# Queries of a gated attention layer built from gated tokens, with the gate rows spread over the partitions by DMA

## The chip, the cores and the metric

One core of one Trainium2 chip runs the whole program. The metric is the device time of one execution in microseconds. Three runs of the kernel before took 1526.23, 1521.68 and 1521.11 us; the median is 1521.68.

## The reference, cut to what matters

Eight sequences of 512 tokens with 128 features pass through two layers. Layer 0 (an RWKV-like scan plus attention over routed tokens) and the state part of layer 1 are left out here, since the change does not alter what they compute. What the change touches is the mixture of attention experts in layer 1:

```python
x: (b, 512, 128); H = 8 heads, E = 5 experts, DH = 64
ss = sigmoid(x @ Ws).reshape(b, t, H, E);  sd = sigmoid(x @ Wd).reshape(b, t, H, E)
ss_g = ss * topk_mask(ss, 3);              sd_g = sd * topk_mask(sd, 3)
q5 = (x @ Wq).reshape(b, t, H, E, DH)      # keys and values likewise from Wkv
q = einsum('bthed,bthe->bhtd', q5, sd_g)   # one gate per token, head and expert
k = einsum('bthed,bthe->bhtd', k5, ss_g);  v = einsum('bthed,bthe->bhtd', v5, ss_g)
attn = softmax(einsum('bhid,bhjd->bhij', q * scale, k))
```

Everything is float32. Because a gate is one number for a token, a head and an expert, q can be made in two ways: gate the projected row (kernel before), or gate the token first and sum over the experts in the projection (kernel after).

## The kernel before, in words

Each engine runs its own list of stages, and semaphores tie the lists together. Layer 1 of sequence i and layer 0 of sequence i+1 are interleaved: `l1_slots` gives the stages of layer 1 in order, and `PLAN` says, for each engine, before which position of that order a stage of layer 0 stands. Position 0 is `emb`, positions 1 to 5 are chunks 0 to 4, position 6 is `state`, and chunk k from 5 on is position k+2. `FIRST` orders layer 0 of the first sequence.

**The chunks.** 60 chunks for each sequence (`l1_chunk`): four token tiles, times keys, queries and values, times five experts, in this order. TensorE (L1239) multiplies the turned tokens `x2T` (128 features by 128 tokens) by one expert's weights for all heads into one PSUM bank of a ring of four. VectorE (L1704) takes the bank one slot later and multiplies it by the gates `sg`. For keys and values, expert 0 is written into the sum, and GpSimd (L765) adds the other four one after the other, from three SBUF buffers; VectorE waits when the adds are three behind. For queries, VectorE adds two of the five gated chunks into their neighbours (L1713), and TensorE turns the remaining three with four 128x128 transposes each (L1253), summing them in a bank, from where ScalarE copies `qT`. Summed keys are turned at L1264.

**Attention** follows in 32 steps (`l1_att`): scores L1277, maximum L1724, exponential L957, transposes L1285, values L1300. The second step needs every add of the chunks.

**Queues.** SyncE issues the DMA in a fixed order. In each sequence it stores v and r of the scan (L622, L624), waits for both stores, loads two pairs of 512 KB each for `vb` and `rb` (L617), loads the next tokens (L605 and L612), and later two more pairs. GpSimd also does the sums of the token mixing (`lerp`, L692) and the products before and after the scan (`kv`, L710; `prod`, L717). VectorE does the scans (L1480). `state` on VectorE ends with a scan over the eight state rows (L1676) and signals `st_ready`.

Of the kernel before, what the change touches and what calls it, by code (L numbers as in the profile page):

```python
# [5 lines left out]
F32 = mybir.dt.float32  # L6
# [30 lines left out]
TAKES = (2, 4)  # L37
TURNED = tuple(e for e in range(E) if e + 1 not in TAKES)
# [8 lines left out]
G_LAG, Q_LAG, S_LAG, K_LAG = 1, 3, 2, 5  # L47
# [3 lines left out]
    "SP": ((0, "vre loadx kwe wsum.0 wsum.1"),),  # L51
    "ACT": ((-4, "tanh"), (1, "lerp vre lerp2 kwe ge"), (12, "gqe"), (15, "gke"), (27, "smalle"),
        (30, "axe.0 axe.1"), (45, "axe.2"), (64, "axe.3"), (72, "exp"), (77, "ptne pte.0"), (80, "oe.0"),
        (83, "pte.1"), (87, "oe.1"), (90, "pte.2"), (94, "oe.2 pte.3"), (97, "yTe"), (100, "oe.3"),
        (111, "xTe gates")),
# [94 lines left out]

def chunk_kind(c):

    return c // (KINDS * E), (KEY, QUERY, VALUE)[c // E % KINDS], c % E
# [114 lines left out]
def layers(nc, x, ddw, mixes, projw, gnw, gnb, qkr, wqn, wkn, wvn, won, nkT, nvT, null_token,  # L268
           winT, winT8, wcat, wg, wg8, bin_, bin8, bg, wout, wout9, wqkv, wsd, wor, out):
    ctx = ExitStack()  # L270
    with ctx:
# [10 lines left out]
        r_d = nc.dram_tensor("r_scratch", (D, T), F32, kind="Internal").ap()  # L282

# [150 lines left out]
        sum_add = ssem("sum_add", 2 * NT * (E - 1)); q_add = ssem("q_add", NT * len(TAKES)); max_done = ssem("max_done", NATT); rden_s = ssem("rden_s", NT)  # L434
        tr_part = ssem("tr_part", NT * (len(TURNED) - 1)); half_add = ssem("half_add", 4 * (NT - 1)); zw_s = ssem("zw_s", NT); pv_done = ssem("pv_done", NATT // 2)
# [21 lines left out]
        for _, s in l1_slots():  # L457
            k = s[1] if len(s) > 1 else None
            if s[0] == "chunk" and k < NCHUNK:
                y_units.append((f"y{k}", "dve", k % 4))  # L460
            if s[0] == "chunk" and 0 <= k - Q_LAG < NCHUNK and chunk_kind(k - Q_LAG)[1:] == (QUERY, E - 1):
                t_units.append((f"q{chunk_kind(k - Q_LAG)[0]}", "act", 0))
# [17 lines left out]
        def q_before(c):  # L480

            return sum(1 for k in range(c) if chunk_kind(k)[1] == QUERY)

        def takes_before(c):

            return sum(1 for k in range(c) if chunk_kind(k)[1] == QUERY and chunk_kind(k)[2] in TAKES)

# [84 lines left out]
        def _(sp):  # L572
# [62 lines left out]

            def l1_store():
# [3 lines left out]
            st = {("l0", "loadx"): l0_loadx, ("l0", "vre"): l0_vre, ("l0", "kwe"): l0_kwe,  # L640
                  ("l0", "wsum"): l0_wsum, ("l1", "store"): l1_store}
# [153 lines left out]
        def _(act):  # L795
# [180 lines left out]
        def _(pe):  # L976
# [256 lines left out]
            def l1_chunk(n):  # L1233
                if n < NCHUNK:
# [579 lines left out]
```

## Time and profile before

| what | value |
|---|---|
| median of 3 runs | 1521.68 us |
| the profiled execution, its own time | 1526.17 us |
| its span, first to last instruction | 1524.3 us |
| mean granted TensorE clock | 0.975 |
| TensorE matmul busy | 1390.7 us, 91% |
| VectorE busy | 1178.4 us, 77% |
| GpSimd busy | 838.8 us, 55% |
| ScalarE busy | 554.6 us, 36% |

The profiled execution lies 4.5 us above the median, and 1.9 us of its time lie outside the span. After the first sequence, 171.1 us pass from one sequence to the next. The stretch quoted most below is the one that begins at 862.6 us, where the chunks of one sequence start.

### The profile page before, as it was taken

How to read it: one execution, taken by the hardware profiler on the slowest of the kernel's cores; microseconds unless marked ns; L12 is line 12 of the kernel's file. 1: busy time of each engine (PE TensorE's matmuls, PEld its weight loads, DVE VectorE, ACT ScalarE, POOL GpSimd, SP SyncE). 2: the span in 40 equal slices, each digit the busy share in tenths (PEclk: the TensorE clock that was granted, in tenths of full speed). 3: DMA queues.
4: the chain of work that ended last, by engine and by line, in shares of the span. 5: the costliest groups of instructions: out<-in, count | busy, mean ns of one | idle time of the engine just before them, and what ended most of it. 6: DMA issues, size and time to landing. Idle time of an engine off the chain costs nothing.

```text
span 1524.3 us, 24129 instructions
## 1 busy us (share of the span) xinstructions
PE 1390.7 (91%) x8983; PEld 920.4 (60%) x8983; DVE 1178.4 (77%) x2064; ACT 554.6 (36%) x1230; POOL 838.8 (55%) x590
## 2 busy tenths in 40 slices
PE   4578899999999899999999899999999899998987
PEld 1377555774567555774567555774567555774465
DVE  6847777878877977878877977787878877878743
ACT  1221212642155312642165312642155312640164
POOL 0245276565656575566656575655656576543622
PEclk8689999999999999999999999999999999999999
DMA  9620020203020120203020120203020120200000
GB/s 307 189 66 11 24 61 0 57 12 90 1 56 2 44 58 1 56 12 90 1 56 2 45 57 1 57 12 90 0 57 1 39 63 1 57 1 8 0 2 8
DMA packets 35989, 64.45 MB, mean 42 GB/s; under 512 B 4305, under 2 KB 21922, under 8 KB 35234
## 3 DMA queue, kind: packets, MB, share of 16 engines
q1 hardware_dynamic: 31728, 51.13, 12.7%
q10 hardware_dynamic: 2610, 8.63, 1.6%
q0 software_dynamic: 1536, 3.15, 0.7%
q8 instruction: 73, 1.20, 0.3%
q14 instruction: 42, 0.34, 0.1%
HBM read 52.15 MB, written 10.75 MB: 41 GB/s over the span
## 4 chain that ended last, share of the span: by engine, by line
PE 71%; DVE 18%; issue 4%; ACT 4%; POOL 2%; ACTq 1%; DMA 0%; SPq 0%; DVEq 0%; POOLq 0%
PE bank L1239 23%; PE bank L1277 8%; PE bank L1285 8%; PE bank L1300 7%; DVE vb L1480 3%; PE bank L1126 3%; DVE yg L1746 3%; PE bank L1253 3%; PE bank L1074 2%; PE bank L1197 2%; PE bank L1144 2%; PE bank L1188 2%; PE bank L1177 1%; POOL lp L692 1%; DVE nmax L1724 1%
## 5 line engine op out<-in xcount | busy, mean ns | idle before, releaser
L1239 PE MATMUL bank<-wqkv_s,x2T 128*128 128x512 f32 x960 | 452.1, 600 | 9.4 <-DVE yg L1704 5.8
L1239 PEld LDWEIGHTS bank<-wqkv_s,x2T 128*128 128x128 f32 x960 | 170.4, 191 | 175.6 <-issue 139.0
L1704 DVE TENSOR_TENSOR yg<-bank,sg 128x512 f32<-128x512 f32 x336 | 221.3, 682 | 67.6 <-PE bank L1239 36.3
L1724 DVE TENSOR_REDUCE nmax<-bank 128x1 f32<-128x512 f32 x256 | 169.7, 679 | 103.9 <-PE bank L1277 103.9
L957 ACT ACTIVATE pr<-bank,nmax 128x512 f32<-128x512 f32 x256 | 175.9, 687 | 65.9 <-DVE nmax L1724 64.2
L848 ACT ACTIVATE pt<-bank 128x512 f32<-128x512 f32 x256 | 153.0, 598 | 112.2 <-PE bank L1285 110.2
L765 POOL TENSOR_TENSOR vv<-vv,yg 128x512 f32<-128x512 f32 x88 | 111.4, 1266 | 119.4 <-DVE yg L1704 112.4
L1285 PE MATMUL bank<-ident,pr 128*128 128x128 f32 x1024 | 165.8, 285 | 1.5 <-DVE yg L1746 1.5
L1277 PE MATMUL bank<-kT,qT 64*128 64x256 f32 x1024 | 146.1, 404 | 13.6 <-ACT pr L957 11.1
L1285 PEld LDWEIGHTS bank<-ident,pr 128*128 128x128 f32 x1024 | 109.0, 141 | 76.2 <-issue 57.3
L1300 PE MATMUL bank<-pt,vv 128*64 128x128 f32 x2048 | 140.2, 279 | 7.7 <-ACT pt L848 7.7
L765 POOL TENSOR_TENSOR oo<-oo,yg 128x512 f32<-128x512 f32 x88 | 119.7, 1360 | 42.2 <-DVE yg L1704 33.9
L779 POOL TENSOR_TENSOR yg<-yg 128x640 f32<-128x640 f32 x48 | 73.0, 1542 | 112.8 <-DVE yg L1746 112.8
L1300 PEld LDWEIGHTS bank<-pt,vv 128*64 128x64 f32 x2048 | 109.3, 136 | 30.5 <-issue 19.0
L692 POOL TENSOR_TENSOR lp<-lp,aa 128x512 f32<-128x512 f32 x40 | 53.3, 1348 | 125.9 <-ACT lp L857 125.9
L1277 PEld LDWEIGHTS bank<-kT,qT 64*128 64x128 f32 x1024 | 89.8, 187 | 49.8 <-ACT pr L957 18.9
L1746 DVE TENSOR_TENSOR yg<-bank,winr 128x1280 f32<-128x1280 f32 x64 | 92.4, 1486 | 32.9 <-issue 14.9
L1480 DVE TENSOR_TENSOR_SCAN vb<-dec,vb 128x512 f32<-128x512 f32 x64 | 114.6, 1831 | 0.8 <-POOL vb L710 0.8
L710 POOL TENSOR_TENSOR vb<-vb,kf 128x1024 f32<-128x1024 f32 x32 | 85.0, 2656 | 15.9 <-DMA vb<-v_scratch 15.9
L848 ACT ACTIVATE ax<-bank 128x512 f32<-128x512 f32 x64 | 38.3, 598 | 151.4 <-PE bank L1126 135.6
L848 ACT ACTIVATE kT<-bank 128x512 f32<-128x512 f32 x32 | 19.1, 596 | 197.2 <-PE bank L1264 197.2
L765 POOL TENSOR_TENSOR vv<-vv,pr 128x512 f32<-128x512 f32 x40 | 61.7, 1542 | 51.6 <-DVE pr L1704 48.0
(264 smaller groups left out, 2338.0 us busy)
## 6 DMA issues: line engine op xcount, KB each, us to landing
vb<-v_scratch SPq DMA_DIRECT2D x32, 512.0 KB, 5.9
rb<-r_scratch SPq DMA_DIRECT2D x32, 512.0 KB, 7.3
wqkv_s<-in_wqkv_dram ACTq DMA_DIRECT2D x1, 3840.0 KB, 13.3
xr<-in_x_dram SPq DMA_DIRECT2D x8, 256.0 KB, 10.2
v_scratch<-vb SPq DMA_DIRECT2D x8, 256.0 KB, 2.0
r_scratch<-rb SPq DMA_DIRECT2D x8, 256.0 KB, 2.0
xTp<-xT_scratch SPq DMA_DIRECT2D x8, 256.0 KB, 9.9
out_dram<-x SPq DMA_DIRECT2D x8, 256.0 KB, 2.3
```

The lines of the kernel that those rows point to most:

```text
L710: gp.tensor_tensor(vb[:, q % 2, :, :], vb[:, q % 2, :, :], kf[:, :].unsqueeze(1).broadcast_to((P, 2, T)), ALU.mult).then_inc(kv_done, 1)
L765: gp.tensor_tensor(dst, dst, gated(c), ALU.add).then_inc(sum_add, 1)
L848: act.activation(dst, src, ACT.Copy, scale=scale).then_inc(banks.free_sem(unit), 1)
L957: act.activation(pr[:, a % 4, :], YB.bank(f"s{a}")[:, :], ACT.Exp, bias=nmax[:, a:a + 1], accum_out=den[:, a:a + 1]).then_inc(y_act, 1)
L1239: pe.matmul(bk[:, :], x2T[:, t * P:(t + 1) * P], wqkv_s[:, kind, e, :], start=True, stop=True)\
L1277: mm = pe.matmul(banks[hp][:, ks], qT[rows, c, t * P:(t + 1) * P], kT[rows, c, ks], start=True, stop=True)
L1285: mm = pe.transpose(bk[:, c * P:(c + 1) * P], pr[:, n % 4, c * P:(c + 1) * P], ident[:, :])
L1300: mm = pe.matmul(OBK[hp * DH:(hp + 1) * DH, h // 2 * P:(h // 2 + 1) * P], vv[:, c, k:k + DH], pt[:, (n - 1 + hp) % 4, c, :], start=(c == 0 ...
L1480: dve.tensor_tensor_scan(v1, dec[:, :], v1, 0.0, ALU.mult, ALU.add).then_inc(scan_done, 1)
L1704: dve.tensor_tensor(gated(c).rearrange("p (h d) -> p h d", h=H), YB.bank(f"y{c}")[:, :].rearrange("p (h d) -> p h d", h=H), g5[:, t, 1 if ...
L1724: dve.tensor_reduce(nmax[:, a:a + 1], YB.bank(f"s{a}")[:, :], X, ALU.max, negate=True)\
L1746: dve.tensor_tensor(yg[:, :].rearrange("p (h e d) -> p h e d", h=H, e=E)[:, h4], TB.bank(f"o{t}")[:, :].rearrange("p (h d) -> p h d", h=H) ...
```

## The change

Keys and values stay as they are. Queries are made differently, in 20 steps for each sequence, one for each pair of heads and expert:

- TensorE turns the 40 query gates of the 512 tokens (four transposes at chunk slot 3), ScalarE copies them to SBUF, SyncE stores them in DRAM (80 KB).
- For each step, SyncE loads the two gate rows of the two heads (2 KB each) spread over all 128 partitions: 512 KB into one of five slots. Step j+5 is asked for when TensorE has finished step j.
- VectorE multiplies `x2T` by the slot in place (128x1024, both inputs in SBUF), two or three slots ahead of its use.
- TensorE projects with two matmuls of 64 columns of weights, each moving 512 tokens, and sums the five experts in one bank per pair of heads. The result is already turned; the query transposes and VectorE's query adds are gone.

The chunks are in a new order: 12 key and value chunks first, then blocks of 3 and 2 query steps between groups of 3 or 4 key and value chunks, and 5 value chunks at the end. The last query step is in slot 54. The plan of layer 0 around them is new too. The numbers ahead of the names are positions.

```diff
-G_LAG, Q_LAG, S_LAG, K_LAG = 1, 3, 2, 5
+NSTEP = HP * E
+G_LAG, S_LAG, K_LAG, GT_AT = 1, 2, 5, 3
+NSLOT = 5
 PLAN = {
-    "SP": ((0, "vre loadx kwe wsum.0 wsum.1"),),
+    "SP": ((5, "vre kwe"), (33, "loadx"), (45, "wsum.0 wsum.1")),
...
-    "POOL": ((-19, "gath dd lerp"), (6, "lerp2"), (9, "kwe"), (21, "kv.0"), (24, "kv.1"),
-        (67, "prod.0 prod.1 norm kv.2"), (83, "kv.3"), (84, "prod.2 prod.3"), (96, "gnsq gn3 base")),
-    "PE": ((-5, "dd"), (6, "vr"), (10, "kw"), (13, "g"), (15, "gq"), (17, "gk"), (20, "small"), (30, "ax.0"),
-        (33, "s.0"), (40, "ax.1"), (41, "s.1"), (50, "ax.2"), (56, "s.2"), (63, "ax.3"), (66, "s.3"),
-        (72, "wsum.0"), (74, "wsum.1"), (77, "ptn"), ...
+    "POOL": ((-19, "gath dd lerp"), (8, "lerp2"), (12, "kwe"), (21, "kv.0"), (32, "kv.1"), (56, "prod.0"),
+        (67, "prod.1 norm kv.2 kv.3"), (84, "prod.2 prod.3"), (96, "gnsq gn3 base")),
+    "PE": ((-5, "dd"), (5, "vr"), (13, "kw"), (15, "g"), (19, "gq"), (22, "gk"), (27, "small"), (32, "ax.0"),
+        (34, "s.0"), (36, "ax.1"), (38, "s.1"), (48, "ax.2"), (49, "s.2"), (62, "ax.3"), (63, "s.3 wsum.0"),
+        (73, "wsum.1"), (77, "ptn"), ...
...
+KV_ORDER = ((KEY, 0), (KEY, 1), (VALUE, 0), (KEY, 2), (VALUE, 1), (KEY, 3), (VALUE, 2), (VALUE, 3))
+Q_BLOCKS = ((12, 3), (15, 2), (18, 3), (21, 2), (25, 3), (28, 2), (32, 3), (35, 2))
...
+        def slot_of(j):
+            k = j % NSLOT
+            if k == NSLOT - 1:
+                return pr[:, 0:2, :].rearrange("p a b -> p (a b)")
+            return pt[:, 2 * k:2 * k + 2, :, :].rearrange("p a b c -> p (a b c)") if k < 2 else yg[:, (k - 2) * 2 * T:(k - 1) * 2 * T]
...
+            def gates_in(j):
+                c, e = divmod(j, E)
+                two = gt_d[now[0]].rearrange("(c j e) t -> c e j t", j=2, e=E)[c, e]
+                sp.dma_start(slot_of(j).rearrange("p (j t) -> p j t", j=2), two.unsqueeze(0).broadcast_to((P, 2, T)))\
+                  .then_inc(gx_in[j % NSLOT], 16)
+            def l1_chunk(n):                                   # SyncE
+                if n == GT_AT:
+                    sp.wait_ge(*YB.was_read("gt"))
+                    sp.dma_start(gt_d[now[0]], gT).then_inc(gt_sent, 16)
+                    sp.wait_ge(gt_sent, at(gt_sent) + 16)
+                    for j in range(NSLOT):
...
+                        if j == NSLOT - 1:
+                            sp.wait_ge(st_ready, at(st_ready) + 1)
+                        gates_in(j)
+                if n < NCHUNK and chunk_kind(n)[1] == QUERY and step_of(n) + NSLOT < NSTEP:
+                    sp.wait_ge(*step_done(step_of(n)))
+                    gates_in(step_of(n) + NSLOT)
...
+                if n == GT_AT:                                 # TensorE
+                    bk = open_(YB, "gt")
+                    pe.wait_ge(gates_ready, at(gates_ready) + 2)
+                    for t in range(NT):
+                        mm = pe.transpose(bk[0:H * E, t * P:(t + 1) * P], g4[:, t, 1, :], ident[:, :])
...
-                c = n - Q_LAG
-                if 0 <= c < NCHUNK and chunk_kind(c)[1] == QUERY and chunk_kind(c)[2] in TURNED:
...
-                    for p_ in range(HP):
-                        mm = pe.matmul(bk[:, p_ * P:(p_ + 1) * P], src[:, p_ * P:(p_ + 1) * P], ident[:, :],
-                                       is_transpose=True, start=(e == TURNED[0] and p_ == 0), stop=(e == E - 1),
+                if n < NCHUNK and chunk_kind(n)[1] == QUERY:
+                    pe.wait_ge(qx_mul, at(qx_mul) + j + 1)
+                    for hp in range(2):
+                        h = 2 * c + hp
+                        mm = pe.matmul(bk[hp * DH:(hp + 1) * DH, :], wqkv_s[:, QUERY, e, h * DH:(h + 1) * DH],
+                                       slot_of(j)[:, hp * T:(hp + 1) * T], start=(e == 0), stop=(e == E - 1))
...
             def l1_chunk(n):                                   # VectorE
+                for j in MADE_AT.get(n, ()):
...
+                    dve.wait_ge(gx_in[j % NSLOT], at(gx_in[j % NSLOT]) + 16 * (j // NSLOT + 1))
+                    xg2 = slot_of(j).rearrange("p (j t) -> p j t", j=2)
+                    dve.tensor_tensor(xg2, x2T[:, :].unsqueeze(1).broadcast_to((P, 2, T)), xg2, ALU.mult)\
+                       .then_inc(qx_mul, 1)
...
-                if kind == QUERY and e in TAKES:
...
-                    dve.tensor_tensor(gated(c), gated(c), gated(c - 1), ALU.add).then_inc(q_add, 1)
```

## Rows read from the trace of the kernel before

**Rows 1.** Windows, one sequence: length; busy PE, PEld, DVE, ACT, POOL; clock, DMA share, GB/s.

```profile
862.60:1033.70 171.10, 162.90 (x1061) 107.18 (x1060) 139.04 (x228) 67.28 (x150) 105.08 (x72) 1.00 0.13 35
```

**Rows 2.** The same columns, for the stretch of chunks.

```profile
862.60:940.20 77.60, 74.26 (x285) 39.38 (x283) 63.27 (x88) 14.29 (x25) 51.04 (x36) 1.00 0.16 44
865.70:945.40 79.70, 76.36 (x313) 41.99 (x312) 62.89 (x87) 15.04 (x29) 54.89 (x40) 1.00 0.15 40
```

**Rows 3.** Durations over the whole span: min, median, max ns.

```profile
L710 POOL TENSOR_TENSOR vb<-vb,kf x32: 2338/2366/3291, 61.5 to 1315.7; 128x1024 f32<-128x1024 f32 x32
L1713 DVE TENSOR_TENSOR yg<-yg x64: 691/693/1662, 189.5 to 1437.7; 128x512 f32<-128x512 f32 x64
```

**Rows 4.** VectorE and GpSimd in order of time, where their SBUF work meets.

```profile
896.04 1.29 DVE L1713 TENSOR_TENSOR yg<-yg 128x512 f32<-128x512 f32 x1
914.00 0.69 DVE L1713 TENSOR_TENSOR yg<-yg 128x512 f32<-128x512 f32 x1
```

```profile
895.51 1.27 POOL L765 TENSOR_TENSOR oo<-oo,pr 128x512 f32<-128x512 f32 x1
914.09 1.73 POOL L765 TENSOR_TENSOR oo<-oo,yg 128x512 f32<-128x512 f32 x1
```

**Rows 5.** GpSimd by line and form, 865.7 to 945.4 us: busy, mean ns, idle before.

```profile
L765 POOL TENSOR_TENSOR vv<-vv,yg 128x512 f32<-128x512 f32 x11 | 13.9, 1267 | 14.4 <-DVE yg L1704 13.6
L717 POOL TENSOR_TENSOR vb<-vb,rb 128x1024 f32<-128x1024 f32 x1 | 2.4, 2355 | 0.0
```

**Rows 6.** VectorE by line and form, whole span: busy, mean ns, idle before.

```profile
L1704 DVE TENSOR_TENSOR yg<-bank,sg 128x512 f32<-128x512 f32 x336 | 221.3, 682 | 67.6 <-PE bank L1239 36.3 <-PE bank L1253 27.5 <-POOL oo L765 2.1
L1508 DVE TENSOR_TENSOR sel<-sel,hmax 128x1024 f32<-128x1024 f32 x16 | 19.4, 1217 | 0.0
```

**Rows 7.** TensorE in order of time: start, length, line.

```profile
808.81 1.03 PE L1177 MATMUL bank<-M_s,xk 128*64 128x512 f32 x4
809.77 0.66 PE L1285 MATMUL bank<-ident,pr 128*128 128x128 f32 x4
...
895.90 0.60 PE L1253 MATMUL bank<-ident,yg 128*128 128x128 f32 x4
896.34 1.02 PE L1239 MATMUL bank<-wqkv_s,x2T 128*128 128x512 f32 x2
897.20 0.60 PE L1264 MATMUL bank<-ident,oo 128*128 128x128 f32 x4
```

**Rows 8.** TensorE's layer-0 projections, 862.6 to 940.2 us: busy, mean ns, idle before.

```profile
L1074 PE MATMUL bank<-lp,projw_s 128*128 128x512 f32 x8 | 4.4, 637 | 2.9 <-ACT kf L848 1.3 <-POOL lp L692 0.9 <-ACT vb L848 0.7
```

**Rows 9.** GpSimd's first and last chunk adds of the last sequence, in order of time.

```profile
1380.63 2.68 POOL L765 TENSOR_TENSOR oo<-oo,yg 128x512 f32<-128x512 f32 x2 [18.52 <-DVE yg L1704]
...
1443.47 2.67 POOL L765 TENSOR_TENSOR vv<-vv,yg 128x512 f32<-128x512 f32 x2 [1.07 <-DVE yg L1704]
```

**Rows 10.** SyncE's issues and the end of state, in order of time.

```profile
868.96 0.33 SPq L622 DMA_DIRECT2D v_scratch<-vb  x1
872.79 0.52 SPq L617 DMA_DIRECT2D vb<-v_scratch  x1
```

```profile
870.85 1.32 DVE L1676 TENSOR_TENSOR_SCAN zst<-xn,pr 8x512 f32<-8x512 f32 x1
```

**Rows 11.** Single DMA issues after 872.7 us: size, us from issue to landing.

```profile
vb<-v_scratch SPq DMA_DIRECT2D x1, 512.0 KB, 4.9
rb<-r_scratch SPq DMA_DIRECT2D x1, 512.0 KB, 7.9
...
vb<-v_scratch SPq DMA_DIRECT2D x1, 512.0 KB, 9.3
...
rb<-r_scratch SPq DMA_DIRECT2D x1, 512.0 KB, 10.7
```

More of the change, by code:

```diff
@@ L36 @@
 SCALE = DH ** -0.5
-TAKES = (2, 4)
-TURNED = tuple(e for e in range(E) if e + 1 not in TAKES)
 NCHUNK = NT * KINDS * E
@@ L148, in was_read, with chunks, ring_place, step_of @@
         return self._read(self._unit(name, back))
-def chunk_kind(c):
-    return c // (KINDS * E), (KEY, QUERY, VALUE)[c // E % KINDS], c % E
+KV_ORDER = ((KEY, 0), (KEY, 1), (VALUE, 0), (KEY, 2), (VALUE, 1), (KEY, 3), (VALUE, 2), (VALUE, 3))
+Q_BLOCKS = ((12, 3), (15, 2), (18, 3), (21, 2), (25, 3), (28, 2), (32, 3), (35, 2))
+def chunks():
+    kv = [(t, kind, e) for kind, t in KV_ORDER for e in range(E)]
+    out, made, j = [], {}, 0
+    for k, c in enumerate(kv):
+        for n in [n for at, n in Q_BLOCKS if at == k]:
+            for i in range(n):
+                made.setdefault(len(out) - n, []).append(j)
+                out.append((j // E, QUERY, j % E))
+                j += 1
+        out.append(c)
+    assert j == NSTEP
+    return out, made
+CHUNKS, MADE_AT = chunks()
+def chunk_kind(c):
+    return CHUNKS[c]
+def ring_place(c):
+    n = sum(1 for k in range(c) if CHUNKS[k][1] != QUERY)
+    return n + 1 if n >= GT_AT else n
+def step_of(c):
+    return CHUNKS[c][0] * E + CHUNKS[c][2]
+LAST_ON_O = max(c for c in range(NCHUNK) if CHUNKS[c][1] != QUERY and ring_place(c) % 4 == 2)
 def l0_slots():
@@ L459, in layers @@
             if s[0] == "chunk" and k < NCHUNK:
[L460 to L462 removed]
+                if k == GT_AT:
+                    y_units.append(("gt", "act", GT_AT % 4))
+                if chunk_kind(k)[1] != QUERY:
+                    y_units.append((f"y{k}", "dve", ring_place(k) % 4))
+                if chunk_kind(k)[1:] == (QUERY, E - 1):
+                    t_units.append((f"q{chunk_kind(k)[0]}", "act", 0))
             if s[0] == "chunk" and 0 <= k - K_LAG < NCHUNK and chunk_kind(k - K_LAG)[1:] == (KEY, E - 1):
@@ L478, in layers, with step_done @@
         OBK = bank[4]
[L480 to L486, printed above, removed]
+        def step_done(j):
+            c, e = divmod(j, E)
+            return TB.filled(f"q{c}") if e == E - 1 else (tr_part, at(tr_part) + c * (E - 1) + e + 1)
+        def slot_of(j):
[3 more added lines that the diff above has]
+            return pt[:, 2 * k:2 * k + 2, :, :].rearrange("p a b c -> p (a b c)") if k < 2 else yg[:, (k - 2) * 2 * T:(k - 1) * 2 * T]
         def adds_before(c):
@@ L640, in _ @@
             st = {("l0", "loadx"): l0_loadx, ("l0", "vre"): l0_vre, ("l0", "kwe"): l0_kwe,
-                  ("l0", "wsum"): l0_wsum, ("l1", "store"): l1_store}
+                  ("l0", "wsum"): l0_wsum, ("l1", "chunk"): l1_chunk, ("l1", "store"): l1_store}
             run({**st, ("p", "st"): p_st_, ("p", "xn0"): p_xn0}, first_stages("SP"))
@@ L929, in l1_chunk @@
             def l1_chunk(n):
-                for kind, u, lag in ((QUERY, "q", Q_LAG), (KEY, "k", K_LAG)):
+                if n == GT_AT:
+                    copy("gt", YB, gT, YB.bank("gt")[0:H * E, :])
+                for kind, u, lag in ((QUERY, "q", 0), (KEY, "k", K_LAG)):
                     c = n - lag
@@ L934, in l1_chunk @@
                         ts = slice(t * P, (t + 1) * P)
-                        turned = TB.bank(f"{u}{t}")[:, :].rearrange("p (c n) -> p c n", c=HP)
-                        copy(f"{u}{t}", TB, (qT if kind == QUERY else kT)[:, :, ts], turned)
+                        if kind == QUERY:
+                            copy(f"q{t}", TB, qT[:, t, :], TB.bank(f"q{t}")[:, :])
+                        else:
+                            copy(f"k{t}", TB, kT[:, :, ts], TB.bank(f"k{t}")[:, :].rearrange("p (c n) -> p c n", c=HP))
             def l1_att(a):
@@ L1589, in l0_ln @@
                     dve.wait_ge(st_ready, at(st_ready))
+                    dve.wait_ge(gt_sent, at(gt_sent))
                 for t in range(NT):
@@ L1686, in l1_chunk @@
                     dve.wait_ge(gates_ready, at(gates_ready) + 2)
-                if kind == QUERY:
-                    old = [k for k in range(c) if chunk_kind(k)[1] == QUERY]
-                    if len(old) >= 3:
-                        ot, _, oe = chunk_kind(old[-3])
-                        if oe == E - 1:
-                            dve.wait_ge(*TB.filled(f"q{ot}"))
-                        elif oe in TURNED:
-                            dve.wait_ge(tr_part, at(tr_part) + sum(1 for k in old[:-2] if chunk_kind(k)[2] in TURNED[:-1]))
-                        else:
-                            dve.wait_ge(q_add, at(q_add) + takes_before(old[-3]) + 1 + (oe in TAKES))
-                elif e == 0:
+                if e == 0:
                     if kind == KEY and t >= 2:
```

55 lines of the change are left out of this document (27 added, 28 removed), and 18 rows, old and new, of the table PLAN.

## The prediction

> **What bounds the kernel now.** I read the windows by sequence first. In a sequence of 171.1 us TensorE is busy for 162.9 us, VectorE for 139.0 and GpSimd for 105.1 [rows 1]. The windows over the chunks say the same: 74.3 of 77.6 us on TensorE, 63.3 on VectorE, 51.0 on GpSimd [rows 2]. TensorE is the bound, and work taken from it is worth its full time as long as nothing else fills up. Then I read the engines in order of time, to see what two of them share. A query add of VectorE, which has both inputs in SBUF, takes 0.69 us in the median and up to 1.66 us [rows 3]. The order of time shows why: one that began at 896.04 while a GpSimd add ran until 896.78 ended at 897.33, 0.55 us after it; and a GpSimd add that began 0.09 us after such a VectorE add took 1.73 us in place of 1.27 [rows 4, 5]. So these two kinds of work run one after the other. The gating of chunks, with one input in PSUM, does not do this: its mean is 0.68 us [rows 6]. I call what they share the port; its load has to be added up. The Trainium skill, in "SBUF — State Buffer", section "Who interferes with whom", says that a VectorE instruction with two SBUF inputs and a GpSimd instruction that reads SBUF fully block each other. By that rule the change trades TensorE time for the time of a lock, which speaks against it; the trace agrees, with the 0.55 us above.
>
> **TensorE, for one sequence.** A chunk costs 0.86 us from start to start, four transposes 0.44 us [rows 7]. Removed: 20 query chunks, 17.2 us, and 12 groups of transposes, 5.3 us. Added: 20 pairs of 64-column matmuls. The nearest row is such a pair of layer 0, L1177, with 0.96 us from its start to the next instruction [rows 7]; its four records are two matmuls that run side by side. In a block of two or three pairs the start-up should be paid once, so between 0.86 and 0.96 us; I take 0.92, or 18.4 us. One group of gate transposes adds 0.44 us. The net is -3.7 us. The new places of the layer-0 projections give them more time: they leave TensorE idle for 2.9 us now [rows 8]. I count half, -1.5 us. TensorE alone would go down by 5.2 us for a sequence.
>
> **VectorE.** Removed: 20 gatings, whose starts lie about 0.62 us apart when back to back (the overlap of the 0.68 us rows), 12.4 us, and 8 adds, 5.5 us without waits. Added: 20 products of 128x1024 from SBUF. The nearest row has this shape and both inputs in SBUF: 1.22 us [rows 6], 24.4 us. The net is +6.5 us, on top of 63.3 busy in 77.6 [rows 2]. That alone fits.
>
> **The port, over the 79.7 us from the first layer-0 sum to the last chunk add [rows 2].** GpSimd's own demand: 32 chunk adds and 5 layer-0 sums at 1.27 us, 47.0 us [rows 5]; two `kv` products at 2.37, 4.7 us [rows 3]; and `prod.0`, 2.4 us [rows 5], which the new plan moves into this stretch, since it stands at position 56 and stood at 67. That makes 54.1 us. VectorE's 20 products hold the port for between 1.1 us each (twice the 0.55 us that a 512-wide add still needed once it had it [rows 4]) and 1.22 us [rows 6]; I take 1.15, 23.0 us. Scans and `state` cost some 3 us, an estimate from the 3.3 us by which GpSimd's busy time (54.9) exceeds its 51.7 us without `prod.0` [rows 2]. The sum is 80.1 us of exclusive work in a stretch that has 79.7. Before, the same count is 51.7 + 8 x 0.6 + 3 = 59.5 us, 75%. So the port takes TensorE's place as the bound. It can't be full: VectorE works in order and can make a product only two or three slots ahead, GpSimd may lag by three adds, and while TensorE does layer 0 both run dry. Ends: full, 80.1 us (+0.4 for a sequence), and 88% full, 91.0 us (+11.3). I take 94%, 85.2 us, **+5.5 us**, the middle, since GpSimd alone is held up even now in dense stretches only by its own chain of adds.
>
> The last sequence has no layer 0 beside it. Its adds run from 1380.63 to 1446.14 us, 65.5 us [rows 9]; the port would need 40.6 + 23.0 + 1, or 64.6 us, at 94% 68.7: +3.2 us. In the attention steps little changes: `wsum.0` (eight transposes, 0.9 us by [rows 7]) leaves them for the chunks' end, where TensorE waits anyway, -0.9 us for each of seven sequences.
>
> **SyncE and the DMA queue.** All DMAs of SyncE land in the order of issue: four loads of 512 KB issued one behind the other took 4.9, 7.9, 9.3 and 10.7 us [rows 11], so each next one lands about 2 to 3 us after the one before. Where the change adds a wait: SyncE now waits at slot 3 for the gate copy, for its store, and for `st_ready`, which came at 872.17; the stores of v and r, issued at 868.96 before, stand behind it [rows 10]. Chain: gates 0 to 4 issued from about 869 to 873 land by about 883; the two stores land about 884; the four pair loads are issued at 884 to 887 and land by about 895; the reload for step 5, ready to go at about 881 when step 0 is done, leaves SyncE only after them, and lands at about 898. VectorE wants it in slot 20, which TensorE reaches at about 894. That is a wait of some 4 us once a sequence, with chunk gating queued behind it on VectorE and the ring of four banks in front of TensorE; later reloads have 8 to 10 slots of over 1 us and are covered. Where the port is the bound the slots come later and part of this wait vanishes; it is within the 94%. The Trainium skill, in "DMA: Bandwidth & Descriptors", section "Anatomy of one DMA — SWDGE (gpsimd) path", fits a DMA as about 2.0 us plus its bytes over 436 GB/s: 3.2 us for 512 KB, an estimate. By that the queue would be empty before step 5's reload is wanted; the rows here show 4.9 us, and they decide.
>
> **Sum.** Seven sequences at +5.5 - 0.9 and the last at +3.2 give +35 us. Against the profiled execution's own 1526.2 us that is 1561; that execution lies 4.5 us above the median, so against the median of 1521.7 it is **1557 us**, +2.3%. About 0.5%, 8 us, is what a measurement of this kernel tells from no change.
>
> **Rivals.**
> - *TensorE stays the bound.* If GpSimd's adds and the products interleave almost without idle port time, or the products hold the port for less than I count, TensorE's -5.2 us come through, 8 times: -42, 1480 us. For it: GpSimd is idle for a third of the stretch now. Against it: the sum of 80 in 79.7 us. It decides where the port needs under about 74 us, 3 us less for each of adds and products. A partial form, -15 to -42, counts here too. Chance 0.27.
> - *The late reload alone.* The port is no bound, but step 5's gates come 4 to 5 us late: -5.2 + 4.6 us for a sequence, 1517 us. Chance 0.12.
> - *Port and reload add up.* +5.5 and +4 for a sequence, 1590 us. For it: VectorE makes up no time after a wait when its port is full. Chance 0.10. It is slower by a mechanism with its place (slot 20, `gx_in` of slot 0) and decides where the reload lands later than VectorE's slot 20.
> - *The change does not do what it says: the two halves of a pair run one after the other.* Then a pair costs 1.72 us, +16 us for a sequence, about 1640 us with the saving of the transposes. L1177 speaks against it [rows 7]. Chance 0.03.
> - *Forecast, the port as the bound*: chance 0.48.
>
> **How the numbers follow.** The forecast's own range, from 80.1 to 91.0 us of port time, is 1521 to 1600 us. The range must also hold most of the faster rival: 1485 to 1598 leaves out 0.03 for serial pairs, the lower part of the first rival, about 0.12, and some of the sum of both waits. Slower by over 0.5%: 0.42 of the forecast's 0.48, plus 0.10, 0.03 and 0.04 of the late reload, 0.59. Faster: 0.25 of the first rival and 0.04 of the second, 0.29. The rest, 0.12, is no change.
>
> **What the profile after would show.** Right: TensorE's busy share falls while its time waiting for VectorE in the chunks grows; the new products have a mean well over 1.22 us, with a minimum near it; GpSimd's chunk adds have a mean over 1.27 us; products plus GpSimd cover nearly all of the chunk stretch; the stretch from one sequence to the next is about 176 us. The pairs should take 0.86 to 0.96 us. A VectorE wait on a DMA once a sequence, near slot 20, shows the reload. Wrong: a sequence near 166 us with TensorE still at 95% in the chunks, or products at 1.22 us throughout, which would mean that they don't meet GpSimd's adds.

## The result, and the profile after

The kernel after takes 1565.72 us (median of 4 runs, 1561.6 to 1567.16), the kernel before beside it on the same chip 1523.95 (4 runs). The ratio is 1.027, with a 95% interval of 1.0247 to 1.0294: slower, as forecast, and 9 us above the forecast of 1557. The profiled execution took 1561.6 us, 35.4 us more than the profiled execution before (1526.17). Engine busy times, from the page of the kernel after:

```profile
PE 1395.9 (89%) x8951; PEld 859.5 (55%) x8951; DVE 1238.2 (79%) x2000; ACT 557.9 (36%) x1238; POOL 950.5 (61%) x590
```

Windows of the kernel after, with the columns of [rows 1]: two whole sequences, then the stretches that answer to [rows 2].

```profile
698.19:877.93 179.74, 167.52 (x1056) 101.27 (x1056) 146.56 (x220) 67.67 (x151) 118.65 (x72) 0.97 0.30 93
877.93:1053.10 175.17, 162.93 (x1056) 99.19 (x1056) 147.12 (x220) 67.66 (x151) 118.56 (x72) 1.00 0.31 95
```

```profile
878.90:960.20 81.30, 73.81 (x281) 31.40 (x279) 70.90 (x80) 14.56 (x26) 64.52 (x35) 1.00 0.55 173
882.10:967.10 85.00, 77.53 (x313) 34.87 (x314) 71.45 (x79) 15.13 (x29) 70.99 (x41) 1.00 0.51 162
```

A sequence at full clock takes 175.2 us in place of 171.1, and TensorE's busy time in it is the same as before, 162.9 us [rows 1]. GpSimd is busy for 13.5 us more, though it does the same 32 adds. The products and GpSimd's adds after, by line and form over the whole span:

```profile
L1759 DVE TENSOR_TENSOR pt<-x2T,pt 128x1024 f32<-128x1024 f32 x64 | 107.2, 1685 | 27.0 <-DMA pt<-gt_scratch 27.0
L1759 DVE TENSOR_TENSOR yg<-x2T,yg 128x1024 f32<-128x1024 f32 x64 | 90.1, 1408 | 0.0
```

```profile
L830 POOL TENSOR_TENSOR vv<-vv,pr 128x512 f32<-128x512 f32 x88 | 149.2, 1695 | 35.0 <-DVE pr L1773 28.0
L830 POOL TENSOR_TENSOR oo<-oo,pr 128x512 f32<-128x512 f32 x80 | 142.5, 1781 | 37.6 <-DVE pr L1773 29.8
```

The products take 1.69 and 1.41 us in the mean, not 1.22 [rows 6], and the adds 1.70 and 1.78, not 1.27 [rows 5]. So far the profile looks like the forecast. The same lines show the late reload: 27.0 us of waits on `pt<-gt_scratch`. In order of time, SyncE, then VectorE, then TensorE, at that place:

```profile
890.17 0.47 SPq L664 DMA_DIRECT2D v_scratch<-vb  x1
...
897.02 0.52 SPq L659 DMA_DIRECT2D vb<-v_scratch  x1
...
900.45 2.17 SPq L681 DMA_DIRECT2D pt<-gt_scratch  x2
```

```profile
911.57 3.12 DVE L1759 TENSOR_TENSOR pt<-x2T,pt 128x1024 f32<-128x1024 f32 x2 [3.96 <-DMA pt<-gt_scratch]
```

```profile
733.95 2.69 PE L1325 MATMUL bank<-pt,wqkv_s 128*64 128x512 f32 x8 [2.25 <-DVE pt L1759]
...
913.70 2.12 PE L1325 MATMUL bank<-pt,wqkv_s 128*64 128x512 f32 x8 [2.25 <-DVE pt L1759]
```

The reload leaves SyncE at 900.45, behind the stores, their wait and the pair loads, and the product starts at 911.57 after 3.96 us of waiting. TensorE waits for 2.25 us. Two sequences have this same wait, at 733.95 and 913.70, and something follows it in the first one only. Windows there:

```profile
730.00:735.00 5.00, 2.75 (x10) 0.62 (x9) 3.39 (x3) 0.00 (x0) 2.72 (x2) 1.00 1.00 369
735.00:740.00 5.00, 5.00 (x31) 3.47 (x32) 2.27 (x3) 0.00 (x0) 1.26 (x1) 0.54 0.63 219
740.00:745.00 5.00, 5.00 (x8) 1.62 (x7) 3.21 (x6) 0.24 (x1) 2.51 (x2) 0.50 0.35 103
```

The granted clock falls to half, 1.2 GHz. That sequence took 179.7 us, the other 175.2. Six sequences with layer 0 beside them lie between two output stores. Two of them have this, at 4.6 us each; a third, from 346.32 us, has a shorter piece at half clock and takes 176.9 us; the other three run at full clock, with a wait of 2.07 or 2.25 us at the same place. The last sequence, without layer 0 beside it, takes 149.0 us between the stores in place of 144.5.

### The profile page after: what moved, and what is told of

The parts are those of the page before. It is cut to its first block, busy times and chain, and to the rows that moved or that the text cites. A ratio compares the mean times of both kernels' runs of the same rounds, so it can differ in the third digit from the quotient of the medians.

```text
span 1559.8 us, 24071 instructions
## 1 busy us (share of the span) xinstructions
PE 1395.9 (89%) x8951; PEld 859.5 (55%) x8951; DVE 1238.2 (79%) x2000; ACT 557.9 (36%) x1238; POOL 950.5 (61%) x590
## 4 chain that ended last, share of the span: by engine, by line
PE 63%; DVE 16%; DMA 7%; ACT 4%; issue 4%; POOL 3%; SPq 1%; ACTq 1%; DVEq 0%; POOLq 0%
PE bank L1315 10%; PE bank L1349 8%; PE bank L1357 8%; PE bank L1372 8%; PE bank L1325 6%; DMA pt<-gt_scratch 5%; PE bank L1195 4%; PE bank L1257 2%; DVE yg L1809 2%; PE bank L1202 2%; POOL oo L830 2%; PE bank L1246 2%; PE bank L1266 2%; DMA r_scratch<-rb 2%; DVE vb L1552 1%
## 5 line engine op out<-in xcount | busy, mean ns | idle before, releaser
L1315 PE MATMUL bank<-wqkv_s,x2T 128*128 128x512 f32 x640 | 313.1, 614 | 10.2 <-DVE yg L1773 6.5
L1315 PEld LDWEIGHTS bank<-wqkv_s,x2T 128*128 128x128 f32 x640 | 113.9, 194 | 150.5 <-issue 109.8
L830 POOL TENSOR_TENSOR vv<-vv,pr 128x512 f32<-128x512 f32 x88 | 149.2, 1695 | 35.0 <-DVE pr L1773 28.0
L830 POOL TENSOR_TENSOR oo<-oo,pr 128x512 f32<-128x512 f32 x80 | 142.5, 1781 | 37.6 <-DVE pr L1773 29.8
L757 POOL TENSOR_TENSOR lp<-lp,aa 128x512 f32<-128x512 f32 x40 | 63.1, 1593 | 122.3 <-ACT lp L922 122.3
L1773 DVE TENSOR_TENSOR pr<-bank,sg 128x512 f32<-128x512 f32 x168 | 112.5, 681 | 29.4 <-PE bank L1315 21.8
L1759 DVE TENSOR_TENSOR pt<-x2T,pt 128x1024 f32<-128x1024 f32 x64 | 107.2, 1685 | 27.0 <-DMA pt<-gt_scratch 27.0
L1552 DVE TENSOR_TENSOR_SCAN vb<-dec,vb 128x512 f32<-128x512 f32 x64 | 109.5, 1752 | 1.3 <-POOL vb L775 1.3
L830 POOL TENSOR_TENSOR oo<-oo,yg 128x512 f32<-128x512 f32 x48 | 73.9, 1540 | 57.2 <-DVE yg L1773 54.7
L782 POOL TENSOR_TENSOR vb<-vb,rb 128x1024 f32<-128x1024 f32 x32 | 81.7, 2556 | 27.0 <-DVE vb L1552 27.0
## 6 DMA issues: line engine op xcount, KB each, us to landing
wqkv_s<-in_wqkv_dram ACTq DMA_DIRECT2D x1, 3840.0 KB, 13.3
```

Source lines behind the costliest of these rows:

```text
L830: gp.tensor_tensor(dst, dst, gated(c), ALU.add).then_inc(sum_add, 1)
L1315: pe.matmul(bk[:, :], x2T[:, t * P:(t + 1) * P], wqkv_s[:, kind, e, :], start=True, stop=True)\
L1552: dve.tensor_tensor_scan(v1, dec[:, :], v1, 0.0, ALU.mult, ALU.add).then_inc(scan_done, 1)
L1759: dve.tensor_tensor(xg2, x2T[:, :].unsqueeze(1).broadcast_to((P, 2, T)), xg2, ALU.mult)\
L1773: dve.tensor_tensor(gated(c).rearrange("p (h d) -> p h d", h=H), YB.bank(f"y{c}")[:, :].rearrange("p (h d) -> p h d", h=H), g5[:, t, 0, :, ...
```

## The experiments

"Chunk stretch" below is the time from the store of one sequence's output to the first scores of the next; "TensorE's work" in it is the sum of the times from one start to the next, less the waits in brackets. The sequence is one at full clock. The work and waits are those of one sequence, the fourth in most traces.

| kernel | time, us | ratio (95%) | sequence | chunk stretch | TensorE work + waits |
|---|---|---|---|---|---|
| before | 1524 to 1526 | 1 | 171.1 | 78.59 | 75.28 + 4.19 |
| after | 1565.72 | 1.027 (1.0247 to 1.0294) | 175.2 | 82.22 | 74.72 + 8.38 |
| e1 pair loads late | 1546.23 | 1.0138 (1.0121 to 1.0155) | 173.9 to 174.5 | 80.99 | 74.69 + 7.18 |
| e8 no reloads | 1543.38 | 1.0134 (1.0107 to 1.0161) | 173.1 | 80.10 | 74.61 + 6.38 |
| e7 full columns | 1532.89 | 1.006 (1.0032 to 1.0088) | 171.3 to 172.8 | 78.61 | 72.02 + 7.49 |
| e6 three banks | 1553.81 | 1.0189 (1.0166 to 1.0213) | 173.7 to 175.0 | 81.98 | 75.15 + 7.71 |
| e5 tokens in PSUM | 1576.54 | 1.0354 (1.0328 to 1.038) | none | 82.13 | 75.43 + 7.58 |
| e9 narrow adds | 1543.84 | 1.0102 (1.0066 to 1.0138) | 171.7 to 172.9 | 78.82 | |
| e10 narrow, before | 1508.5 | 0.9884 (0.9861 to 0.9908) | 169.65 | 77.12 | |
| e12 scans late | 1550.29 | 1.0172 (1.0155 to 1.0188) | 173.6 to 175.4 | 78.95 to 80.81 | |

Work and waits are counted through the first scores, so they add up to 0.9 us more than the stretch, in every row. Over the sequences at full clock the stretch lies between 80.9 and 81.5 us in e1, 78.3 and 79.9 in e7, 80.7 and 82.0 in e6, 78.8 and 80.0 in e9. The kernels were measured in four rounds, each beside the kernel before, whose medians were 1524.47 us (e1 to e4), 1525.71 (e5 to e8), 1525.39 (e9 to e11) and 1526.27 (e12); across rounds the ratios are the safer measure. The ten runs of e7 spread from 1526.57 to 1546.35 us.

**e1_pairs_late: the reload.** SyncE loads the first pair as in the kernel after, and the other three only after the reloads for steps 5 to 7.

```diff
-    "SP": ((5, "vre kwe"), (33, "loadx"), (45, "wsum.0 wsum.1")),
+    "SP": ((5, "vre kwe"), (17, "pairs"), (33, "loadx"), (45, "wsum.0 wsum.1")),
...
-                for q in range(2):
-                    pair(vb, v_d, q, vb_in)
-                    pair(rb, r_d, q, rb_in)
+                pair(vb, v_d, 0, vb_in)
+
+            def l0_pairs():
+                pair(rb, r_d, 0, rb_in)
+                pair(vb, v_d, 1, vb_in)
+                pair(rb, r_d, 1, rb_in)
```

> The changed kernel, with three of the four pair loads of layer 0 issued behind the reloads of steps 5 to 7 (position 17) and not ahead of them. Theory A, the port is the bound: the wait on VectorE for the gates of step 5 goes, but GpSimd and the products fill the place, so at most 1 us for a sequence, 1557 to 1566 us. Theory B, the late reload: VectorE's wait of 4.0 us and TensorE's of 2.3 us go in each of 8 sequences, and with them the half clock that follows in two of them (4.6 us each), 1566 - 18 - 10 = 1530 to 1545 us. Theory C, changes of the tile form on TensorE: no effect but that of B, since TensorE's own work stays the same.

Measured: 1546.23 us, 19.5 less than after. The sequence falls by 1.2 us, and no sequence of the trace has the long stretch at half clock. Eight times 1.2 is 10 us, two times 4.6 is 9 us, which comes near the 19.5. This split is rough: the two profiled executions differ by 15.7 us only, and the other three runs of the kernel after had a lower mean clock (0.966 to 0.969) than the profiled one (0.972), so more of the clock's part lies in executions without a trace. The waits for the DMA are down from 27.0 to 8.8 us. What is left is 22 us above before.

**e8_no_reloads** leaves the 15 reloads of a sequence out, so that steps 5 to 19 use gates of earlier steps.

```diff
-                if n < NCHUNK and chunk_kind(n)[1] == QUERY and step_of(n) + NSLOT < NSTEP:
-                    sp.wait_ge(*step_done(step_of(n)))
-                    gates_in(step_of(n) + NSLOT)
```

> The changed kernel with the 15 reloads of each sequence left out (the first five loads stay, later steps multiply a slot again, so the queries are wrong from step 5 on); a product waits for the pair that read its slot. If the late reload and nothing else of the DMA costs time, it meets the run with the pair loads moved, 1543 to 1550 us. If other reloads or the bandwidth cost too, it lies below that, at 1530 to 1542 us. If the half clock came from something else than the wait, it stays above 1552 us.

Measured: 1543.38 us, within 3 us of e1, and the ratios don't tell the two apart. By the sequences (173.1 us against 173.9 to 174.5), the 15 gate loads cost 0.9 to 1.4 us each sequence beyond the one late load.

**e2_full_columns** and **e7_full_pairs: the 64-column matmuls.** One matmul of 128 columns takes the place of each pair; the second head then uses the first head's gates. e7 also has the pair loads of e1.

```diff
-                    for hp in range(2):
-                        h = 2 * c + hp
-                        mm = pe.matmul(bk[hp * DH:(hp + 1) * DH, :], wqkv_s[:, QUERY, e, h * DH:(h + 1) * DH],
-                                       slot_of(j)[:, hp * T:(hp + 1) * T], start=(e == 0), stop=(e == E - 1))
+                    mm = pe.matmul(bk[:, :], wqkv_s[:, QUERY, e, 2 * c * DH:2 * (c + 1) * DH],
+                                   slot_of(j)[:, 0:T], start=(e == 0), stop=(e == E - 1))
```

> The changed kernel, with each query pair of two 64-column matmuls replaced by one matmul of 128 columns of weights that moves only the first head's gated tokens; the second head of each pair is computed from the wrong gates, loads and products stay. Theory C, a change between 64 and 128 columns costs TensorE about 0.1 us: TensorE's own work in the chunk stretch falls from 74.2 us by 1.5 to 3.5 us, chunks go back to 0.88 us from 0.92 and a query step takes 0.86 to 0.90 us. Theory A, the port is the bound: TensorE's saving turns into waits, the total stays within 1555 to 1568 us. If TensorE is the bound after all, the total falls by 12 to 28 us, to 1538 to 1554 us.

> Full 128-column query steps (second heads from the wrong gates, as before) with the pair loads behind the reloads, to be held against the run with the pair loads alone, 1546 us. Theory C, changes of the tile form: 2 to 3.5 us less of TensorE work for a sequence, with the chunks' step back from 0.92 to 0.88 us; if TensorE bounds the stretch, 1518 to 1532 us, and if the port does, 1540 to 1548 us.

e2 says nothing as a total: its four runs took 1542.56 and 1569.38 to 1570.73 us, and in the trace of a long one every sequence has 10.2 us at half clock behind TensorE's wait for the reload. e7 has no such wait: 1532.89 us, 13.3 less than e1 (12 us by the ratios, with some 5 either way by their intervals). Its order of time on TensorE, and below it the same instructions in e1:

```profile
930.88 1.88 PE L1326 MATMUL bank<-pt,wqkv_s 128*128 128x512 f32 x4
932.60 1.02 PE L1326 MATMUL bank<-yg,wqkv_s 128*128 128x512 f32 x2
933.45 0.60 PE L1336 MATMUL bank<-ident,oo 128*128 128x128 f32 x4
933.89 2.74 PE L1318 MATMUL bank<-wqkv_s,x2T 128*128 128x512 f32 x6
936.47 1.02 PE L1326 MATMUL bank<-yg,wqkv_s 128*128 128x512 f32 x2
937.33 1.02 PE L1326 MATMUL bank<-pr,wqkv_s 128*128 128x512 f32 x2
938.18 3.60 PE L1318 MATMUL bank<-wqkv_s,x2T 128*128 128x512 f32 x8
```

```profile
940.28 1.94 PE L1328 MATMUL bank<-pt,wqkv_s 128*64 128x512 f32 x8
942.05 1.03 PE L1328 MATMUL bank<-yg,wqkv_s 128*64 128x512 f32 x4
943.01 0.66 PE L1338 MATMUL bank<-ident,oo 128*128 128x128 f32 x4
943.50 2.74 PE L1318 MATMUL bank<-wqkv_s,x2T 128*128 128x512 f32 x6
946.18 1.08 PE L1328 MATMUL bank<-yg,wqkv_s 128*64 128x512 f32 x4
947.09 1.03 PE L1328 MATMUL bank<-pr,wqkv_s 128*64 128x512 f32 x4
948.04 3.70 PE L1318 MATMUL bank<-wqkv_s,x2T 128*128 128x512 f32 x8
```

Read the starts. Two steps take 1.72 and 1.77 us, the step at the end of a block 0.85 and 0.96, three chunks 2.58 and 2.68. The extra time sits mostly where the tile goes from 128x64 to 128x128 or back, about 0.1 us each time at the instruction itself, and partly in the transposes and ordinary chunks that stand next to a pair. The whole piece, with three changes in it, takes 7.30 and 7.76 us, or 0.15 us for each change. The Trainium skill, in "TensorEngine Tiling (Array Packing)", section "Key Properties", says that a change of the tiling mode drains TensorE; by that rule the price is paid per change and not per matmul, and the two traces agree. In the chunk stretch TensorE's work falls by 2.67 us from e1 to e7, and the stretch by 2.38: nearly all of it comes through, although VectorE and GpSimd have not changed.

**e3_three_banks, e4_psum_x, e6_three_banks_pairs, e5_psum_x_pairs: the port.** The chunks use three banks (e3; e6 with late pairs). In e4 and e5 the fourth bank holds the turned tokens, by one identity matmul a sequence, and the products then have one input in SBUF.

```diff
+                    pe.matmul(bank[5][:, :], ident[:, :], x2T[:, :], start=True, stop=True).then_inc(xp_s, 1)
...
-                    dve.tensor_tensor(xg2, x2T[:, :].unsqueeze(1).broadcast_to((P, 2, T)), xg2, ALU.mult)\
+                    dve.tensor_tensor(xg2, bank[5][:, :].unsqueeze(1).broadcast_to((P, 2, T)), xg2, ALU.mult)\
```

> The changed kernel with three PSUM banks for the chunks in place of four, the products still from SBUF: the control for the next run. All theories: the same or slower, 1563 to 1590 us, since TensorE can run one chunk less ahead of VectorE.

> As the three-bank control, but the freed bank holds the turned tokens (one more matmul with the identity for each sequence, about 0.9 us), and the products read them there, so they have one SBUF input. Theory A, the port: products fall to a mean near 1.22 us, GpSimd's chunk adds to 1.27 us, and the kernel is faster than the control by 2 to 6 us for a sequence, 16 to 48 us. Theory B, the late reload: products and adds get shorter all the same, but the wait for the gates of step 5 grows by what they save, and the total is within 8 us of the control. Theory C says nothing of it.

> Three chunk banks, products from SBUF, and the three pair loads behind the reloads: the control for the next run, now without the wait for the gates of step 5. The late reload cost the four-bank kernel 19.5 us, so about 1574.8 - 20, 1550 to 1560 us.

> As the control of this call, but the products read the turned tokens from the freed bank. Theory A, the port costs time once no DMA wait hides it: 2 to 5 us for a sequence less than the control, after 0.9 us for the added matmul, so 1515 to 1540 us. Rival, the port's waits are hidden beside TensorE's work: the matmul with the identity is all that shows, 0 to 8 us over the control, 1553 to 1567 us.

e3 took 1574.75 us (ratio 1.0337, 1.0308 to 1.0366) and e4 1585.3 (1.0386, 1.0369 to 1.0404). The lines of e6, two inputs in SBUF, and of e5, one:

```profile
L1762 DVE TENSOR_TENSOR pt<-x2T,pt 128x1024 f32<-128x1024 f32 x64 | 110.5, 1736 | 0.0
L833 POOL TENSOR_TENSOR oo<-oo,pr 128x512 f32<-128x512 f32 x80 | 136.3, 1704 | 38.3 <-DVE pr L1776 31.0
```

```profile
L1765 DVE TENSOR_TENSOR pt<-bank,pt 128x1024 f32<-128x1024 f32 x64 | 76.9, 1212 | 0.0
L833 POOL TENSOR_TENSOR oo<-oo,pr 128x512 f32<-128x512 f32 x80 | 102.1, 1276 | 77.5 <-DVE pr L1779 71.2
```

The waits at the port are real, and nearly gone: 1.74 to 1.21 us, and 1.70 to 1.28 (two smaller groups of adds still take 1.39 and 1.43). Nothing is gained. The stretch is 81.98 us with them and 82.13 without; e5's added matmul takes 0.86 us (888.88 to 889.74), so without it the port was worth 0.7 us in this sequence, and not more in the others of e6, whose stretches are as long or shorter. e4 and e5 are even slower as totals, by 10.5 and 22.7 us. In e5 TensorE's waits have gathered at one place, and the clock is at half behind it. TensorE there, and the windows:

```profile
965.11 1.20 PE L1321 MATMUL bank<-wqkv_s,x2T 128*128 128x512 f32 x2 [3.05 <-DVE vv L1779]
```

```profile
960.00:965.00 5.00, 2.05 (x5) 0.57 (x3) 5.00 (x5) 0.00 (x0) 4.93 (x2) 1.00 0.00 0
965.00:970.00 5.00, 4.80 (x18) 3.17 (x18) 2.77 (x6) 0.78 (x2) 2.69 (x3) 0.60 0.00 0
970.00:975.00 5.00, 5.00 (x14) 3.21 (x14) 1.05 (x2) 1.27 (x3) 1.34 (x2) 0.50 0.00 0
```

**e9_narrow_pairs, e10_narrow_before, e11_narrow_full_pairs: GpSimd and the port together.** The chunk adds are made on 64 of their 512 columns, in e1, in the kernel before and in e7.

```diff
-                    gp.tensor_tensor(dst, dst, gated(c), ALU.add).then_inc(sum_add, 1)
+                    gp.tensor_tensor(dst[:, 0:64], dst[:, 0:64], gated(c)[:, 0:64], ALU.add).then_inc(sum_add, 1)
```

> The kernel of e1_pairs_late, with GpSimd's 32 chunk adds of a sequence made on 64 of their 512 columns (keys and values wrong in the other columns). Every stage, bank, wait and matmul stays. This takes about 40 us of GpSimd's work per sequence, and the lock that goes with it, from beside VectorE's products, without touching TensorE's order. Theory A (the lock or GpSimd holds the chunks back): the stretch of the chunks falls from 81.0 us towards what TensorE would need by the prediction, 73 to 75 us, 8 times, and the time from 1546 to 1485 to 1500 us. Theory B (TensorE's own order bounds: its work of 74.7 us plus short waits for banks): products at 1.22 us, but the stretch loses only the waits that name GpSimd and a part of those that name VectorE, 1 to 2 us of 7.2; 1530 to 1540 us.

> The kernel before with the same narrowed adds (keys and values wrong in the other columns), as the control: what GpSimd's adds cost there. Theory A: the kernel before used the lock for 75% by my count, so it gains little, 0 to 0.5 us per sequence, and the gain of e9_narrow_pairs is larger by 5 us per sequence or more. Theory B: both gain the same within 1 us per sequence: here 1518 to 1525 us.

> The kernel of e7_full_pairs (one matmul of 128 columns per step, so the second head of a pair uses the first head's gates; pair loads late) with the same narrowed adds. Here TensorE has 2.7 us less work per sequence, so VectorE and GpSimd should be nearer to being the bound. Theory A: a gain of over 5 us per sequence against 1533 us, to below 1495 us. Theory B: 1 to 2 us per sequence, 1517 to 1526 us. A gain larger than that of e9_narrow_pairs would show that the lock comes next as soon as TensorE's work is gone.

One sequence at full clock of e9, and one of e10:

```profile
698.51:870.24 171.73, 162.17 (x1056) 99.39 (x1056) 140.80 (x220) 67.61 (x151) 85.06 (x72) 1.00 0.31 97
```

```profile
855.04:1024.69 169.65, 162.47 (x1060) 107.45 (x1060) 132.98 (x228) 67.22 (x150) 72.56 (x72) 1.00 0.14 36
```

GpSimd is busy for 35.5 us less than in e1 (120.6), and the products are down to 1.47 us (`pt`) and 1.22 (the others). The stretch falls by 2.2 us and the sequence at full clock by 2.2. The kernel before, with 75% of the port used by my count, gains 1.5 us in each from the same edit. So what the new products add to the price of GpSimd's work is 0.7 us per sequence, the same bound as from e5. This fits theory B; the 5 us per sequence or more of theory A are not there. As totals e9 gains only 2.4 us, and e10 16.9: of e9's six sequences with layer 0 beside them, four have a piece at half clock behind the wait at the chunks' end, and take 175.0 to 176.6 us. e11 took 1530.2 us (1.0034, 1.0017 to 1.0052), 2.7 less than e7, where theory B said 7 to 16 and theory A over 38. The intervals of e7 and e11 overlap, and every sequence of e11's trace has such pieces (mean clock 0.953), so e11 rules out theory A and measures nothing finer.

**e12_scan_late_pairs: the end of the chunks.** At the same place e1 waits for 1.11 us, e9 for 2.23 and e5 for 3.05. VectorE there, in e1, e9 and e5:

```profile
947.58 3.36 DVE L1555 TENSOR_TENSOR_SCAN vb<-dec,vb 128x512 f32<-128x512 f32 x2
```

```profile
942.66 4.48 DVE L1555 TENSOR_TENSOR_SCAN vb<-dec,vb 128x512 f32<-128x512 f32 x2
```

```profile
958.74 5.13 DVE L1558 TENSOR_TENSOR_SCAN vb<-dec,vb 128x512 f32<-128x512 f32 x2
```

Two scans of the next sequence stand between the gatings of the last chunks, and TensorE runs out of banks behind them. e12 moves them behind the chunks, in e1.

```diff
-        (56, "scan.1 se.2"), (65, "se.3"),
+        (56, "se.2"), (64, "scan.1"), (65, "se.3"),
```

> The kernel of e1_pairs_late with one stage of VectorE, the pair of scans that stands among the last chunk products (L1555, 3.36 us at 947.58 in that trace), moved from position 56 to 64, behind the chunks. In the trace of e1_pairs_late TensorE fills its four banks and then waits 1.11 us for the products behind these scans, in e9_narrow_pairs 2.23 us and in e5_psum_x_pairs 3.05 us; time won earlier by TensorE is given back there. Theory C (this place sets when the chunks end): the wait is gone and the stretch of the chunks falls from 81.0 to 79.5 to 80 us; with the scans then beside the attention steps, where VectorE has idle time but not much in a row, 0.3 to 0.8 us of it come back; 1536 to 1543 us. Theory B alone (TensorE's own work bounds everywhere): the wait moves to another place, 1544 to 1548 us.

Measured: 1550.29 us, 4.1 more than e1. TensorE of e1 and of e12:

```profile
952.86 1.13 PE L1352 MATMUL bank<-kT,qT 64*128 64x256 f32 x8 [1.11 <-DVE pr L1776]
```

```profile
953.97 1.13 PE L1352 MATMUL bank<-kT,qT 64*128 64x256 f32 x8
...
961.42 1.13 PE L1352 MATMUL bank<-kT,qT 64*128 64x256 f32 x8 [1.64 <-DVE pr L1776]
```

The wait of 1.11 us is gone, and one of 1.64 us stands at the second group of scores, where the scans (3.76 us from 956.94) now hold up a gating. Both hold in all six sequences with layer 0 beside them. In this one the stretch fell by 0.2 us only, as TensorE waited 1.6 us for a product elsewhere in it; in the other five it takes 78.95 to 80.08 us, about 1 us less than in e1. So the first half of theory C came, the place did set when the chunks ended. Its second half failed: from the first scores to the next output store the sequence takes 94.6 us in place of 92.95, so 1.7 us were lost there where 0.3 to 0.8 had been expected. By the medians e12 is slower than e1, though the two intervals just touch.

## Why the prediction was right or wrong

**Sign and size: right, by luck in the size.** 1557 was forecast, 1565.7 measured, inside the range; a sequence at full clock grew by 4.1 us where +5.5 - 0.9 had been forecast. Even the stretch whose port time had been added up came out as forecast, 85.0 us against 85.2. The steps below show that something else filled it.

**The port as the bound: this step failed.** Its inputs held: the two large groups of products have means well over 1.22 us, with a minimum of 1.21 and a maximum of 2.32, and the adds take 1.5 to 1.8 us in the mean. The Trainium skill, in "SBUF — State Buffer", section "Who interferes with whom", says that a VectorE instruction with at most one SBUF input does not contend with GpSimd; e5 agrees (1.21 and 1.28 us). What did not follow is that 80 us of exclusive work in 80 us sets the time. Its price is 0.7 us per sequence, by two ways of taking the load away (e5, e9 less e10). The 94% was no limit either: e7 has the same products and adds, and its stretch from the first layer-0 sum to the last chunk add, 868.82 to 950.13, takes 81.3 us, so the counted 80.1 us would fill 99% of it. VectorE works two or three steps ahead and GpSimd may lag by three adds; this is the likely reason why TensorE hardly feels a wait at the port, but no run took these leads away. One reserve stays open: in e5 and e9 part of what the port gave back was lost again behind the scans (3.05 and 2.23 us of waiting where e1 has 1.11), so with that place cleared the price could be 1 to 2 us higher. That pair of edits was not tried together. The "+5.5 us" was my choice of 94% use between two ends; the run shows that the sum of shared time is no forecast of the stretch while its waits have somewhere to go.

**TensorE's -3.7 us of work: mis-sized.** It measured -0.56 in the chunk stretch. A step was taken at 0.92 us and is 0.964 (19.28 us for 20), and a key or value chunk went from 0.879 to 0.918 (39 in the stretch, 1.5 us). The changes of tile between blocks were not in my sum. Without them, in e7, the work is 3.26 us below before, near the forecast's 3.7. By e1 against e7 this is worth some 12 to 13 us in all. In the time as a whole it is a large part of what I had put down to the port, and it speaks against the first rival too: TensorE stayed the bound, as that rival said, but it had saved nothing.

**The idle time of 1.5 us that was to go: wrong.** The waits at the layer-0 projections fell from 2.9 to 2.3 us, not by half, and TensorE's waits in the stretch as a whole grew by 4.2 us. 1.2 are the reload's, and 0.8 us appeared with the other reloads in the queue (e1 less e8). 1.1 stand at the scans. Two more are new ahead of the first query step: 0.65 us at 890.52 for VectorE and 0.90 at 893.40 for GpSimd's adds. In the kernel after:

```profile
890.52 1.98 PE L1315 MATMUL bank<-wqkv_s,x2T 128*128 128x512 f32 x4 [0.65 <-DVE yg L1773]
893.40 0.63 PE L1335 MATMUL bank<-ident,oo 128*128 128x128 f32 x4 [0.90 <-POOL oo L830]
```

Both are in e8 and e7 too and gone in e9, with narrow adds, so GpSimd's adds set them, ahead of the products. Even e7, with 3.26 us less work than before, needs the same stretch as before, since its waits are 3.3 us longer. That part has no single cause that I could take away: narrow adds remove 1.5 us of waits from e1 but 1.0 from the kernel before as well, and moved scans remove 1.1 and cost 1.7 further on. No run keeps the old order of chunks and the old plan, so what these cost by themselves stays open.

**The 0.9 us that were to leave the attention steps: wrong.** From the first scores to the next output store a sequence took 92.6 us before and 92.9 after. `wsum.0` did not reach the end of the chunks; it starts 4.8 us behind the first scores, at 964.93. The last sequence grew by 4.5 us between the stores, where 3.2 had been forecast, and the time up to the first of these stores fell by 1.5, which was not in the sum.

**The late reload: place and length right, but not "within the 94%".** VectorE waited for 3.96 us at the product of slot 0, where about 4 were forecast; TensorE felt 2.25 of it, and the net per sequence was 1.2. What I had not counted is the clock: 4.6 us in two sequences of the trace. Taking the late reload away gave 19.5 us, where the forecast had counted it as part of the port's.

**The other rivals.** The pairs of matmuls run side by side (0.96 us, not 1.72). Port and reload did not add up to 1590. Two figures of the prediction do not follow from its own terms: serial pairs would give about 1608 us, not 1640 (20 pairs at 1.72 us for 22.5 us of removed work, with the 0.44 and the -1.5, eight times), and 80.1 to 91.0 us of port time would give 1517 to 1602, not 1521 to 1600. Neither changes the account above.

So +42 us is, by removal: some 20 the reload with the clock behind it, some 12 to 13 the 64-column form, and 7 to 9 left at e7 that stay spread over short waits. The near hit of the total is luck: an error upwards for the port, of nearly 5 us a sequence, and errors downwards for the tile changes, the new waits, the reload and the clock, none of which had a term in the sum.

## What to carry to other kernels

A shared resource that is full by its sum is a bound only if the work can't run ahead of it: before giving it a price, ask how far each side may lead, and test by taking the load away, in the kernel before as well. A total that comes out as forecast does not show its mechanism; here the forecast's own stretch agreed within 0.2 us, for another reason. Count the changes between kinds of work on the engine that bounds, not only the work, since a saving of 4% in matmul time can go to the seams between them. And a wait of TensorE can cost more than its length where the clock falls behind it, so a load that can be asked for earlier should not queue behind ones that nobody needs yet.

## What the runs showed of the hardware that I had not expected

- After TensorE had waited for 2.25 us, the granted clock was 0.54 and 0.50 in the next two windows of 5 us in one sequence, and 1.00 throughout in another with the same wait (733.95 and 913.70 us). After 2.23 us at the chunks' end it fell in four of e9's six sequences, after 3.05 in all of e5's, after 1.46 in one of e7's six. In e1, with 1.11 us there, it did not, but e1 has two short pieces at half clock elsewhere (from 387.5 and 1258 us) with no wait of over 0.6 us in the 12 us before them. What decides was not found.
- A change between a 128x64 and a 128x128 tile costs TensorE 0.1 to 0.15 us here (e1 against e7), part of it in the matmuls next to the change.
- The scans of VectorE, at 1.7 us each in the mean, took 4.48 us as a pair in e9 and 5.13 in e5 where the pair in e1 took 3.36. In e9 a `prod` of GpSimd had begun 0.16 us before them; no run tests whether that is the cause.
- The gate loads move 84 MB more from HBM (136 MB against 52), at a measured 4.8 us for 512 KB, and cost TensorE about 1 us per sequence but for one that was issued late.
